# A projection stage that stores differences of neighbouring cells and odd cells in place of all cells, with chunks running on across images

## The diff under test

The projections form the cells of the convolution themselves. Per tile and chunk `stage` now holds three half-width columns of a 17-row field (even minus odd, odd minus next even, odd): 3 x 17 x 8 = 408 values in place of 17 x 17 = 289, for each phase and image, in SBUF and in `qkv_scratch`. VectorE forms the two differences, GpSimd the odd column, the one edge column and the border row, which was zeroed once before. `stage` is two chunks deep instead of four. Queries go through a buffer `qw` of their own. ScalarE takes over the second copy of the turned tiles (`vT`) from VectorE. The next chunk's normalisation is placed between the copies, and the last chunk of an image prepares the first of the next; the group norm's links are spread over chunks 4 to 6.

In the convolved heads the differences are gone: one ScalarE instruction makes the high part of all three columns of a kind, one VectorE instruction the low part, and the order of their work within a step is changed. The loads of cells are 408/289 as large.

```diff
--- before.py
+++ after.py
...
-PN = PBK * PBK
+HALF = NB // 2
+COLUMNS = 3
+PN = COLUMNS * PBK * HALF
...
-        stage = sb("stage", [P, 4, QT, 2, PN])
+        stage = sb("stage", [P, 2, QT, 2, COLUMNS, PBK, HALF])
         kv = sb("kv", [P, 2, 4, 512])
...
+        def staged(j0, n, k, x0=0, x1=HALF):
+
+            r = n // 4
+            return stage[:, n % 2, j0:j0 + 2, :, k, r:r + NB, x0:x1].rearrange("p t a y x -> p (t a) y x")
+
+        def every_second(buf, t0, n, first, count=HALF):
+            return buf[:, n % 2, t0:t0 + 2, :].rearrange("p t (a y x) -> p (t a) y x", a=2, x=NB)[:, :, :, first:first + 2 * count - 1:2]
...
+                        sp.dma_start(qkv_dram[P * t:P * t + P, p0:p0 + 2, image(i, par), :],
+                                     stage[:, n % 2, j, :, :, :, :].rearrange("p a k y x -> p a (k y x)"))\
+                            .then_inc(stored[n % 2], 16)
+
+                    def keys_values(n, u):
+                        own.wait_ge(kv_diff, 2 * (NCH * b + n) + u + 1)
+                        own.wait_ge(kv_odd, 2 * (NCH * b + n) + u + 1)
+                        tile(n, 2 * u, kv_stored)
+                        tile(n, 2 * u + 1, kv_stored)
+
+                    def queries(n):
+                        own.wait_ge(q_diff, NCH * b + n + 1)
+                        own.wait_ge(q_odd, NCH * b + n + 1)
+                        tile(n, 5, q_stored)
+                        tile(n, 4, q_stored)
                         own.wait_ge(qs_ready, NCH * b + n + 1)
                         for t in (1, 0):
                             sp.dma_start(qr_dram[P * t:P * t + P, 2 * n:2 * n + 2, image(i, par), :],
...
+                    for n in range(NCH):
+                        keys_values(n, 0)
+                        if n > 0:
+                            queries(n - 1)
+                        keys_values(n, 1)
+                    queries(NCH - 1)
...
+        def keys_values_free(eng, b, n):
+            at_least(eng, kv_stored[n % 2], 16 * 4 * (4 * b + n // 2))
+
+        def queries_free(eng, b, n):
+            at_least(eng, q_stored[n % 2], 16 * 2 * (4 * b + n // 2))
+
+        def cells_free(eng, g):
+
+            at_least(eng, t_full, 4 * (g - 1))
+            at_least(eng, kv_diff, 2 * (g - 1))
+            at_least(eng, kv_odd, 2 * (g - 1))
...
-            pool.memset(stage[:, 0:2, :, :, :], 0.0).then_inc(zeroed, 1)
-            pool.wait_ge(zeroed, 3)
...
+                    def border(n):
+
+                        row = NB * (1 - n // 4)
+                        keys_values_free(pool, b, n)
+                        queries_free(pool, b, n)
+                        pause(0, n)
+                        pool.memset(stage[:, n % 2, :, :, :, row, :].rearrange("p t a k x -> p (t a) k x"), 0.0)\
+                            .then_inc(bordered, 1)
+
+                    def edge(buf, t0, j0, n):
+
+                        if n % 2:
+                            pool.tensor_scalar(staged(j0, n, 0, 0, 1), every_second(buf, t0, n, 0, 1), -1.0, None, ALU.mult)
+                        else:
+                            pool.tensor_copy(staged(j0, n, 1, HALF - 1, HALF), every_second(buf, t0, n, NB - 1, 1))
+
+                    def keys_values(n, u):
+                        g = NCH * b + n
+                        pool.wait_ge(kv_ready, 2 * g + u + 1)
+                        pool.wait_ge(kv_ready_v, 2 * g + u + 1)
+                        keys_values_free(pool, b, n)
+                        pause(1 + u, n)
+                        edge(kv, 2 * u, 2 * u, n)
+                        pool.tensor_copy(staged(2 * u, n, 2), every_second(kv, 2 * u, n, 1 - n % 2)).then_inc(kv_odd, 1)
...
+                        pause(3, n)
+                        edge(qw, 0, 4, n)
+                        pool.tensor_copy(staged(4, n, 2), every_second(qw, 0, n, 1 - n % 2)).then_inc(q_odd, 1)
+                        for t in range(2):
+                            last = pool.tensor_scalar(qs[:, n % 2, t, :], qw[:, n % 2, t, :], 0.0, None, ALU.max)
+                        last.then_inc(qs_ready, 1)
...
+            def normal(b, n, par, ct):
...
+            normal(0, 0, 0, 0)
+            high(0, 0, normal(0, 0, 0, 1))
...
-                    split(b, 0, par)
                     for n in range(NCH):
-                        if n + 1 < NCH:
-                            split(b, n + 1, par)
-                        o0 = QT * (NCH * b + n)
+                        ahead = (b, n + 1, par) if n + 1 < NCH else (b + 1, 0, 1 - par)
...
                             act.activation(kT[:, u, :, :].rearrange("p a c -> p (a c)"), t_ps[:, 0, :], ACT.Relu)\
                                 .then_inc(k_turned, 1)
+                            act.wait_ge(t_full, 4 * g + 2 * u + 2)
+                            act.activation(vT[:, u, :, :, 0:SQ].rearrange("p a q c -> p (a q) c"),
+                                           t_ps[:, 1, :].rearrange("p (a c) -> p a c", c=SQ), ACT.Copy).then_inc(v_turned, 1)
                         key(0)
+                        if more:
+                            normal(*ahead, 0)
+                        if n == 6 and not (last_body and par == 1):
+                            norm_std(act, b + 1, T, ns)
                         key(1)
                         turned(0)
+                        if more:
+                            high(ahead[0], ahead[1], normal(*ahead, 1))
                         act.wait_ge(o_full, o0 + 5)
-                        if isinstance(b, int) and b == 0 and n == 0:
-                            act.wait_ge(zeroed, 3)
-                        stage_free(act, b, n)
-                        queries_copied(act, b, n)
-                        act.activation(inside(0, n), dense(o_ps[:, 1, :]), ACT.Copy).then_inc(q_ready, 1)
+                        queries_read(act, g)
+                        act.activation(qw[:, n % 2, 0, :], o_ps[:, 1, :], ACT.Copy).then_inc(q_ready, 1)
                         turned(1)
-                        if n == 6 and not (last_body and par == 1):
-                            norm_std(act, b + 1, T, ns)
...
-                        for j in range(3):
-                            product(b, n, j)
+                        means = variances = None
+                        if n == 5 and not (last_body and par == 1):
+                            means, variances = norm_group_sums(pe, b + 1, T, mv, stat_ps, K["gavg"], ns)
+                        product(b, n, 0)
+                        product(b, n, 1)
+                        if means:
+                            means()
+                        product(b, n, 2)
                         turn(b, n, 0)
                         product(b, n, 3)
                         sum_vk(b, n, 0)
                         product(b, n, 4)
+                        if variances:
+                            variances()
                         turn(b, n, 1)
                         product(b, n, 5)
                         sum_vk(b, n, 1)
-                        if n == 6 and not (last_body and par == 1):
-                            for link in norm_group_sums(pe, b + 1, T, mv, stat_ps, K["gavg"], ns):
-                                link()
...
+            def differences(buf, t0, j0, n, made):
+
+                if n % 2:
+                    dve.tensor_tensor(staged(j0, n, 0, 1, HALF), every_second(buf, t0, n, 1, HALF - 1),
+                                      every_second(buf, t0, n, 2, HALF - 1), ALU.subtract)
+                    last = dve.tensor_tensor(staged(j0, n, 1), every_second(buf, t0, n, 0), every_second(buf, t0, n, 1),
+                                             ALU.subtract)
+                else:
+                    dve.tensor_tensor(staged(j0, n, 0), every_second(buf, t0, n, 0), every_second(buf, t0, n, 1), ALU.subtract)
+                    last = dve.tensor_tensor(staged(j0, n, 1, 0, HALF - 1), every_second(buf, t0, n, 1, HALF - 1),
+                                             every_second(buf, t0, n, 2, HALF - 1), ALU.subtract)
+                last.then_inc(made, 1)
...
-                    split(b, 0)
...
+                    def value(n, u):
+                        g = NCH * b + n
+                        dve.wait_ge(o_full, QT * g + 2 * u + 2)
+                        if u == 0:
+                            cells_free(dve, g)
+                        dve.tensor_copy(kv[:, n % 2, 2 * u + 1, :], o_ps[:, (2 * u + 1) % 3, :]).then_inc(kv_ready_v, 1)
+
+                    def keys_values(n, u):
+                        g = NCH * b + n
+                        dve.wait_ge(kv_ready, 2 * g + u + 1)
+                        dve.wait_ge(kv_ready_v, 2 * g + u + 1)
+                        keys_values_free(dve, b, n)
+                        differences(kv, 2 * u, 2 * u, n, kv_diff)
+
+                    def queries(n):
+                        g = NCH * b + n
+                        dve.wait_ge(q_ready, g + 1)
+                        dve.wait_ge(q_ready_v, g + 1)
```

(195 more changed lines are left out.)

54 lines of the change are left out of this document (29 added, 25 removed).

## The program it belongs to

```python
x = x + window_mixing(_gn(x))                      # first block, not touched
v = _gn(x)
qkv = jnp.einsum('bchw,oc->bohw', v, w_qkv)        # 256 -> 768 channels
y = conv 5x5, depthwise, padding 2, of qkv         # w_dw
y = conv 1x1 in groups of 8 channels, of y         # w_pw
mqkv = concatenate([qkv, y], axis=1).reshape(B, -1, 24, 4096)
q, k, v = relu(mqkv[:, :, :8]), relu(mqkv[:, :, 8:16]), mqkv[:, :, 16:]   # v gets a row of ones
vk = einsum('bhdn,bhen->bhde', v, k)
out = einsum('bhde,bhen->bhdn', vk, q); out = out[:, :, :-1] / (out[:, :, -1:] + 1e-15)
x = x + batch_norm(einsum('bchw,oc->bohw', out, w_proj))
```

## Where the time went without the edit

| | us |
|---|---|
| time, median of 3 runs (lowest, highest) | 2984.84 (2979.17, 2986.88) |
| profiled execution: its own time | 2985.0 |
| profiled execution: span | 2983.3 |

### Profiler output for the unedited kernel

The page is one execution under the profiler, slowest core; times in us unless marked ns, Lnnn a source line. Parts: engine busy times, 40 slices in busy tenths (PEclk is TensorE's granted clock), DMA queues, the critical chain, the costliest instruction groups (busy, mean ns, idle before and its releaser), DMA issues. The chain is left out here.

```text
span 2983.3 us, 59149 instructions
## 1 busy us (share of the span) xinstructions
PE 2674.3 (90%) x20991; PEld 2042.4 (68%) x20991; DVE 2098.9 (70%) x3290; ACT 1529.5 (51%) x2201; POOL 866.1 (29%) x1109
## 2 busy tenths in 40 slices
PE   4999979999989999788999899899989969999997
PEld 4777767777767777566777677677767736666665
DVE  4666665445534544399999999999999857677774
ACT  4656645444544454356565666566566523333332
POOL 6300005444434444400000000000000027777776
PEclk9999999999999999899999999999999979999999
DMA  4635337765767776755555555555555466776662
GB/s 154 223 139 211 142 116 209 243 232 196 234 217 225 211 234 182 231 129 133 131 132 132 129 132 138 131 129 131 133 131 131 123 208 246 262 264 234 239 240 113
DMA packets 285087, 534.63 MB, mean 179 GB/s; under 512 B 35185, under 2 KB 232561, under 8 KB 279281
## 3 DMA queue, kind: packets, MB, share of 16 engines
q1 hardware_dynamic: 274256, 468.11, 52.2%
q0 software_dynamic: 7936, 38.80, 3.8%
q10 hardware_dynamic: 2720, 25.43, 2.3%
HBM read 281.26 MB, written 254.15 MB: 179 GB/s over the span
## 5 line engine op out<-in xcount | busy, mean ns | idle before, releaser
L1619 POOL TENSOR_TENSOR ql<-q,qh 128x1024 fp32r<-128x1024 f32 x128 | 303.9, 2397 | 1180.7 <-ACT qh L1647 1180.7
L1265 PE MATMUL c_ps<-dh,wh 128*128 128x512 f32 x1152 | 483.2, 419 | 128.0 <-ACT m2s L1184 91.4
L1265 PE MATMUL c_ps<-dh,wl 128*128 128x512 f32 x1152 | 456.0, 396 | 0.0
L1265 PE MATMUL c_ps<-dl,wh 128*128 128x512 f32 x1152 | 455.7, 396 | 0.0
L1177 ACT ACTIVATE dh<-diff 128x1088 fp32r<-128x1088 f32 x192 | 213.8, 1113 | 431.8 <-DVE diff L1383 429.0
L886 PE MATMUL o_ps<-xh,wqh 128*128 128x512 f32 x768 | 333.8, 435 | 45.5 <-DVE xl L966 36.6
L1265 PEld LDWEIGHTS c_ps<-dh,wh 128*128 128x128 f32 x1152 | 217.2, 189 | 220.6 <-issue 140.5
L886 PE MATMUL o_ps<-xl,wqh 128*128 128x512 f32 x768 | 310.2, 404 | 0.0
L886 PE MATMUL o_ps<-xh,wql 128*128 128x512 f32 x768 | 308.6, 402 | 0.0
L1383 DVE TENSOR_TENSOR diff<-raw 128x544 f32<-128x544 f32 x384 | 261.5, 723 | 10.7 <-DMA raw<-qkv_scratch 10.7
L1265 PEld LDWEIGHTS c_ps<-dl,wh 128*128 128x128 f32 x1152 | 216.9, 188 | 51.8
(11 more groups left out here) (203 smaller groups left out, 5361.7 us busy)
## 6 DMA issues: line engine op xcount, KB each, us to landing
qkv_scratch<-stage SPq DMA_DIRECT2D x384, 289.0 KB, 4.6
raw<-qkv_scratch SPq DMA_DIRECT2D x192, 578.0 KB, 5.1
qr_scratch<-qs SPq DMA_DIRECT2D x128, 256.0 KB, 3.9
yq_scratch<-qy SPq DMA_DIRECT2D x64, 512.0 KB, 5.5
q<-yq_scratch SPq DMA_DIRECT2D x128, 256.0 KB, 4.2
q<-qr_scratch SPq DMA_DIRECT2D x128, 256.0 KB, 4.9
ox<-x_scratch SPq DMA_DIRECT2D x8, 4096.0 KB, 15.2
out<-ox SPq DMA_DIRECT2D x8, 4096.0 KB, 12.6
```

The source lines that it names most:

```text
L1265: last = pe.matmul(c_ps[:, bank(hp, j, kind, m), :], w[hp][:, kind, part, o:o + P], cells[:, :, HALF * dy:HALF * dy + HALF * NB], start=(k ...
L1619: pool.tensor_tensor(parity_of(ql, n, tp), parity(n, tp), parity_of(qh, n, tp).bitcast(F32), ALU.subtract)\
```

## Measured

New time over old: 0.9325, so faster.

The kernel after takes 2783.23 us (median of 4 runs, 2778.58 to 2788.71), the kernel before 2985.86 us beside it: 202.6 us less, a ratio of 0.9325 with an interval of 0.93 to 0.9349. The profiled execution spans 2786.6 us, 196.7 us less than the 2983.3 of before.

What follows compares the result with a forecast made beforehand. VectorE was taken to pace the convolved heads, with only TensorE's idle time to win. From 2984.8 us, 86 us off the heads and 37 us off the projections gave 2862 us, range 2825 to 2912 us.

Steps and rivals of the forecast that it cites:

- 86 us from the convolved heads: Convolved heads: 1.35 of TensorE's 1.7 us idle a step come back over 64 steps, 86 us.
- 37 us from the projections: Projections: most of TensorE's 36.6 us and some 11 us of waits go, less a few new small waits: 37 us.
- differences out of the loop between VectorE and ScalarE: Convolved heads: ScalarE makes m2s copies late, waiting for differences; removing them takes 4.1 us a step off VectorE.
- how much idle time of TensorE there was to win in the convolved heads: Convolved heads: TensorE idle 1.7 us of a 17.4 us step, filling 15.7 us alone; 1.35 us come back.
- The low parts: Convolved heads, VectorE: 6.0 us a step become 5.55 us, one of 1,632 columns taking 1.85 us.
- VectorE's remaining work: Convolved heads: VectorE falls from 16.2 to about 11.6 us a step, under TensorE's 15.7 us.
- TensorE's wait for the first split of an image: Projections, image starts: 36.6 us of TensorE waits, most of which goes with chunks running on.
- the waits for the norm's sums: Projections: some 11 us of TensorE waits, counted with the first-split waits, most of which goes.
- VectorE's new work in the projections: Projections: six more difference instructions a chunk, two copies fewer; about 10 us of work in a 12 us chunk.
- The DMA, named as the strongest way to slower: Projections: DMA share rises from 0.72 to about 95%; engines may wait on stores; slower overall had chance 0.05.
- The 3010 us forecast for that case: Stores delay all engines, 110 us an image instead of 100, and late loads cancel the heads' gain: 3010 us.

## Review

### Why the prediction was wrong

The forecast was 2862 us; it was to be 86 us from the convolved heads and 37 us from the projections. Measured were 202.6 us less, 2783.2 us; in the profiled executions 136.5 us came from the convolved heads and 56.2 us from the projections. The direction and both places were right, both sizes too small.

**The main cause: differences out of the loop between VectorE and ScalarE.** In the convolved heads VectorE made differences, ScalarE waited for them before their high parts and so copied the first product (m2s) late, and VectorE and TensorE waited for that copy. The prediction named this. With subtractions of the same size put back on VectorE and nothing waiting for them, the kernel took 2835 us (new order of the work, which alone took 2783 us) and 2861 us (old order, which alone took 2776 us): the load is worth 52 to 85 us. With ScalarE made to wait for them as well, it took 3007 us: the wait on top is worth 145 us in that form.

In lengths of the stage, with the old order of the work: 1108.2 us before, 1049.4 with the load put back and no wait, 970.2 without the load. VectorE had 16.1 us of work in a step in the first two. So the load was worth 79 us, and the other 59 us belong to the wait of ScalarE. With the new order, and the differences kept, without a wait, and gone, the lengths were 1099.7, 1023.6 and 971.7 us: 52 and 76 us, though there the subtractions that nothing waits for stood at other places than the differences. The part put down to the wait is had by subtraction, and it holds one thing more that no run tried alone: before, each kind of cells took two instructions for its high part and two for its low part, and after it takes one of each. The order of the work within a step is not a cause of any size: the old order without differences took 2776 us, 7 us less than the new one, and the new order with differences 2976 us against 2986.

**The step that failed: how much idle time of TensorE there was to win in the convolved heads, and how much of it would come back.** The prediction said 1.7 us of idle in a step that TensorE alone fills in 15.7 us, of which 1.35 us would come back. A step took 17.3 us (1108.2 / 64), and TensorE alone fills 15.2 us (971.7 / 64), so 2.1 us a step were to be had. That the idle was read too small is some 28 us of the miss. The idle time in a row runs from the modelled end of one matmul to the start of the next, but matmuls start every 0.23 us and last 0.39 us: each wait hides some 0.17 us, and short waits do not show at all. By the starts of successive convolution products, the time over 0.231 us each adds up to 161 us before and 27 us after, 134 us less, where the waits listed for the same stretch came to 102 and 2 us, 100 us less; the 62 waits for m2s alone had 1.87 us from start to start, where the rows gave 1.47 us of idle. On top of that the prediction left 0.35 us a step (22 us) as not won, with no row behind it. After, TensorE is busy 970.8 of 973 us: all of it was won.

**The low parts: right.** A low part is one subtraction on VectorE. One of 1,632 columns was to take 1.85 us by the slope of two sizes; it takes 1.854. The Trainium skill, VectorE: DVE Perf Modes, section "The TRN2 errata", gives (N + 151) / 0.96 ns for an fp32 tensor_tensor of N columns. By that the estimates are 1857 ns for 1,632 columns and 724 ns for 544, and the trace agrees (1854 and 722 to 723).

**VectorE's remaining work: 11.6 us a step was said, 12.4 us measured (796 us / 64).** The differences were taken off at 4.1 us a step and the low parts, three instructions in place of six, at 0.45 us, both by the durations of the instructions. But an instruction of VectorE starts about 0.08 us before the one ahead of it ends: a difference lasts 0.72 us and takes 0.64 us from start to start. So nine instructions fewer in a step took off 3.8 us and not 4.6. It did not matter here: 12.4 is still well under 15.2.

**Projections: 37 us said, 56 us measured.** TensorE's wait for the first split of an image was to go, and it went (36.6 to 8.1 us); the waits for the norm's sums, put at some 11 us, went from 10.8 to 3.1 us. With the preparation of the next image's first chunk taken out again, the kernel took 36 us more, so that is the size of running on. What the sum had no term for is the clock: behind such waits products ran at the lower level of TensorE's clock, 103 slow ones before and 20 after, about 0.2 us more each, 16 us in all, although the maximum duration of the products, nearly twice the median, stood in the trace. Taking running on out again brought 61 slow products back (12 us of the 36). Of the 103, 71 stood behind gaps at image starts and 32 behind the norm's sums of four images. The other 21 us of the 56 stay without running on: by the starts of matmuls, the sums for the norm, spread over chunks, took 7 us less, and some 12 us went from the steps between a product and the turn behind it; these were not tried one by one.

**VectorE's new work in the projections did no harm.** About 10 us in a chunk of 12 were said; it was 9.1 us in 11.7. It went from 381 to 580 us busy in the stage, 77% of it, and TensorE's waits for its copies ahead of the turns went from 8.4 to 4.7 us.

**The DMA, named as the strongest way to slower, did not bind.** The share in the projections was to be 95%; it is 84%. The error is that share was scaled by bytes. A cell packet grew from 1,156 to 1,632 bytes (41%), its median time from 53 to 69 ns (30%) and its mean, which the share adds up, from 62 to 73 ns (17%), and stores landed in 4.0 us, no later than the 4.4 us of before. The 3010 us forecast for that case do not follow from its terms either: eight images at 10 us more each and no gain in the heads would be about 3065 us.

### What to carry to other kernels

Work moved out of an engine that another one waits for can be worth more than its load alone, here 137 us against 52 to 79: look for pairs of waits that point at each other (ScalarE on VectorE's differences, VectorE on ScalarE's copy), and price load and wait separately, by adding the load without the wait. What a full TensorE stage can win is read from the starts of successive matmuls against their undisturbed pitch, not from the idle time between modelled ends (134 us against 100 here); and if a part of it is left out of the forecast, name the wait that will keep it. Moving the preparation of a tile ahead across a loop border also wins back the products that ran at the lower clock behind the gap, 12 of the 36 us here.

### What the runs showed of the hardware

The larger packets of cells were cheaper by the byte in stores and dearer in loads. Stores from SBUF in the projections: 46 ns for 1,024 bytes, 53 ns for 1,156, 69 ns for 1,632 (medians). Loads of the cells from DRAM in the convolved heads: 274 ns for 4,624 bytes before and 460 ns for 6,528 after, 68% more for 41% more bytes. Size alone is not the reason, which stays open: the image loads of the projections, 16,384 bytes a packet, took 611 ns. The DMA share of the heads went from 0.52 to 0.82 while 132 became 198 GB/s. No engine's wait shows it in the kernel after, so it cost nothing, but less room is left than the bytes suggest: with the load put back on VectorE in the old order, ScalarE waited 67.9 us for these loads in 850 us.

Products at the lower clock level stood behind gaps of TensorE. In the projections before there was a group of 7 to 13 of them at each of the eight image starts, behind gaps of 3.3 to 10.6 us. Four more groups, of 8 each, stood near 527, 728, 831 and 1,039 us, behind the norm's sums, where TensorE had stood idle only 0.9 and 0.6 us within some 3 us. After, only two groups were left: at the start of the stage, and near 817 us behind one gap of 7.0 us that the profile puts down to issue. The granted clock is 0.50 of full speed in both kinds of group, here behind the norm's sums before and behind the 7.0 us after:

```profile
527.10:530.30 3.20, 3.20 (x9) 2.52 (x8) 0.78 (x4) 0.60 (x1) 0.00 (x0) 0.50 1.09 273
...
817.50:821.70 4.20, 4.20 (x10) 3.29 (x11) 0.00 (x0) 1.21 (x2) 0.35 (x1) 0.50 1.04 390
```

The norm's sums of the other three images (near 627, 938 and 1,139 us) had the same idle times and no such group. Why the clock fell was not tried further.
